# Three rotating row buffers, split transfers and shared transpose copies in the layer-norm passes of a transformer layer

**Profile.** One profiled execution on the slowest core, in us unless ns is written; L12 is line 12 of the kernel. 1 busy time (PEld: TensorE's weight loads), 2 busy tenths in 40 slices (PEclk: granted clock), 3 DMA queues, 4 the chain that ended last, 5 costly groups with the idle time before them and its releaser, 6 DMA issues.

```text
span 3530.5 us, 37069 instructions; the slowest of 8 cores (3512.7 to 3530.5 us)
## 1 busy us (share of the span) xinstructions
PE 2528.0 (72%) x12132; PEld 1239.2 (35%) x12132; DVE 1225.3 (35%) x1820; ACT 1318.1 (37%) x1397; POOL 284.0 (8%) x537
## 2 busy tenths in 40 slices
PE   2336767483755847787651299999999999999990
PEld 2223343342423424342211144444444444444440
DVE  4551112121211212222124453535353535353534
ACT  2223345444454544220002362626262626262612
POOL 0000111101101011000110010101010101010100
PEclk7557889786977979986985599999999999999995
DMA  4227985745738457001323462626262626262614
GB/s 115 95 90 205 258 256 142 230 151 183 207 138 252 146 188 213 3 4 30 42 41 107 129 211 76 210 77 206 80 204 83 203 84 200 87 197 90 197 36 178
DMA packets 128890, 498.17 MB, mean 141 GB/s; under 512 B 14832, under 2 KB 39408, under 8 KB 96960
## 3 DMA queue, kind: packets, MB, share of 16 engines
q1 hardware_dynamic: 54176, 327.25, 27.3%
q0 software_dynamic: 74528, 168.56, 19.7%
HBM read 512.46 MB, written 16.84 MB: 150 GB/s over the span
## 4 chain that ended last, share of the span: by engine, by line
PE 36%; DMA 20%; ACT 17%; DVE 16%; issue 10%; DVEq 1%; POOL 0%; ACTq 0%; SPq 0%; POOLq 0%
PE R L1418 36%; ACT arena_x L1418 6%; DMA arena_x<-DownR 5%; DMA arena_x<-GateL 5%; DVE arena_d L1418 4%; DVE arena_b L1418 3%; ACT qmC L1418 3%; DMA hbufB<-WoR 2%; DVE stats L1418 2%; ACT stripA L1418 2%; DVE stripB L1418 2%; ACT arena_d L1418 2%; ACT stripB L1418 2%; DMA wqkD<-WqL 2%; DMA arena_x<-x_spill 1%
## 5 line engine op out<-in xcount | busy, mean ns | idle before, releaser
L1418 PE MATMUL R<-arena_c,arena_d 128*128 128x512 bf16 (+3 forms) x4480 | 1013.0, 379 | 64.9 <-DVE arena_d L1418 31.5
L1418 PEld LDWEIGHTS R<-arena_c,arena_d 128*128 128x128 bf16 x4480 | 437.6, 99 | 616.1 <-issue 121.3
L1418 ACT ACTIVATE arena_x<-arena_x 128x2048 f32<-128x2048 f32 x192 | 366.3, 1908 | 460.8 <-DMA arena_x<-UpL 185.2
L1418 PE MATMUL R<-arena_b,arena_d 128*128 128x512 bf16 x2048 | 451.7, 384 | 16.9 <-DVE arena_d L1418 16.9
L1418 ACT ACTIVATE arena_d<-arena_x,s_up 128x1024 bf16<-128x1024 f32 x128 | 146.4, 1144 | 613.3 <-DVE arena_d L1418 597.0
L1418 PE MATMUL R<-ident_b,arena_x 128*128 128x128 f32 x512 | 124.6, 420 | 334.8 <-ACT arena_x L1418 310.9
L1418 PEld LDWEIGHTS R<-arena_b,arena_d 128*128 128x128 bf16 x2048 | 202.0, 99 | 266.6 <-issue 31.8
L1418 PE MATMUL R<-stripA,ones 128*128 128x512 bf16 x192 | 58.9, 365 | 274.1 <-ACT stripA L1418 273.1
L1418 DVE TENSOR_TENSOR R<-R,arena_d 128x128 f32<-128x128 f32 x256 | 75.8, 299 | 491.2 <-PE R L1418 487.9
L1418 PE MATMUL R<-arena_d,arena_a 128*128 128x256 bf16 x2048 | 227.0, 274 | 25.0 <-DMA arena_d<-WvR 25.0
L1418 DVE CAST arena_d<-R 128x256 bf16<-128x256 f32 (+1 forms) x192 | 98.7, 514 | 373.6 <-PE R L1418 373.6
(11 more groups left out here) (133 smaller groups left out, 2624.6 us busy)
## 6 DMA issues: line engine op xcount, KB each, us to landing
arena_x<-UpL SPq DMA_DIRECT2D x64, 1024.0 KB, 7.7
arena_x<-GateL SPq DMA_DIRECT2D x64, 1024.0 KB, 6.2
arena_x<-DownR SPq DMA_DIRECT2D x64, 1024.0 KB, 6.4
arena_x<-UpL SPq DMA_DIRECT2D x128, 512.0 KB, 4.8
arena_x<-GateL POOLq DMA_DIRECT2D x128, 512.0 KB, 4.6
arena_x<-DownR POOLq DMA_DIRECT2D x128, 512.0 KB, 6.0
arena_x<-xs SPq DMA_DIRECT2D x16, 1024.0 KB, 5.8
arena_x<-xq SPq DMA_DIRECT2D x16, 1024.0 KB, 6.0
```

The costliest lines, as they stand in the source:

```text
L1418: ins = getattr(eng, m)(*a, **k)
```

**Old kernel.**

| | us |
|---|---|
| median of 3 runs | 3534.9 |
| range of the runs | 3534.53 to 3683.66 |
| the profiled execution's own time | 3532.04 |
| its span, slowest core (core 5) | 3530.5 |
| PE busy in the span | 2528.0 (72%) |
| ACT busy | 1318.1 (37%) |
| DVE busy | 1225.3 (35%) |
| POOL busy | 284.0 (8%) |

**Reference program.**

```python
x = x + layernorm(attn(layernorm(x)))   # q,k,v,o projections; scores times a tril mask, then softmax
x = x + layernorm(ffn(layernorm(x)))    # ternary-quantised W_up, W_gate, W_down
# ternary: scale = mean(|W|); clip(round(W/scale), -1, 1) * scale
# ffn: hidden = silu(x @ up.T) * (x @ gate.T); hidden @ down.T
```

**Patch.** A third row buffer `xtC`, with its own small statistics, is laid over the last third of the arena and linked to what lies there. All three normalising passes rotate through three buffers. Each row tile is loaded as two halves, from SyncE and from GpSimd, and the stores of the second and the final pass are split likewise. Of the four copies of transposed groups, the second and the fourth go to ScalarE.

```diff
+    xtC = alias_at(arena_x_h, "xtC", (128, p.D), F32, delta=8 * p.D)
+    for _b in (fsDnA, fsDnB, hbufA, hbufB, wqkA, wqkB, wqkC, wqkD):
+        link_pair(xtC, _b)
...
-        def dma_in(engname, dst, dst_ap, src_ap, deps=()):
-            q = qof(dst, "i")
+        def dma_in(engname, dst, dst_ap, src_ap, deps=(), tag="i"):
+            q = qof(dst, tag)
             @sec(engname)
             def _(e, w):
                 w.wait(*deps)
                 dst.wr(w)
                 tok = q.inc(e.dma_start(out=dst_ap, in_=src_ap))
                 dst.note_write(tok)
...
+        def load_xtile(xt, src_ap):
+            hD = p.D // 2
+            dma_in("sync", xt, xt.ap[:, 0:hD], src_ap[:, 0:hD])
+            dma_in("gpsimd", xt, xt.ap[:, hD:p.D], src_ap[:, hD:p.D], tag="i2")
...
-                @sec("vector")
-                def _(v, w, grp=grp, nj=nj, trb=trb):
...
+                if grp % 2 == 0:
+                    @sec("vector")
+                    def _(v, w, grp=grp, nj=nj, trb=trb):
...
+                else:
+                    @sec("scalar")
+                    def _(sc, w, grp=grp, nj=nj, trb=trb):
+                        trb.rd(w)
+                        dstT.wr(w)
+                        dst = dstT.ap.rearrange("p (c t) -> p c t", c=p.DC)
+                        tk = eA.inc(sc.activation(
+                            dst[:, grp * 4:grp * 4 + nj, t0:t0 + 128],
+                            trb.ap.rearrange("p (j t) -> p j t", j=4)[:, 0:nj, :],
+                            AF.Identity))
...
+        xrot = [(xtA, mvA, rstdA), (xtB, mvB, rstdB), (xtC, mvC, rstdC)]
...
-                xt = xtA if i % 2 == 0 else xtB
-                mv = mvA if i % 2 == 0 else mvB
-                rstd = rstdA if i % 2 == 0 else rstdB
+                xt, mv, rstd = xrot[i % 3]
...
-                dma_in("sync", xt, xt.ap[:, :], src[t0:t0 + 128, :])
+                load_xtile(xt, src[t0:t0 + 128, :])
...
-                dma_in("sync", xt, xt.ap[:, :],
-                       x1_spill[qk * 128:(qk + 1) * 128, :])
+                xt, mv, rstd = xrot[qk % 3]
+                load_xtile(xt, x1_spill[qk * 128:(qk + 1) * 128, :])
...
-                dma_store("sync", out_d[qk * 128:(qk + 1) * 128, :],
-                          xt, xt.ap[:, :])
+                dma_store("sync", out_d[qk * 128:(qk + 1) * 128, 0:p.D // 2],
+                          xt, xt.ap[:, 0:p.D // 2])
+                dma_store("gpsimd", out_d[qk * 128:(qk + 1) * 128, p.D // 2:p.D],
+                          xt, xt.ap[:, p.D // 2:p.D], tag="o2")
```

More of the change, by code:

```diff
@@ L314, in build_program @@
     mvA = sb("mvA", (128, 2), F32)
+    mvC = sb("mvC", (128, 2), F32)
+    nmrC = sb("nmrC", (128, 1), F32)
+    rstdC = sb("rstdC", (128, 1), F32)
     mvB = sb("mvB", (128, 2), F32)
@@ L372, in qof @@
         if key not in dma_ctrs:
-            dma_ctrs[key] = Counter(nc, f"q{tag}{len(dma_ctrs)}", 16)
+            dma_ctrs[key] = Counter(nc, f"q{tag}.{len(dma_ctrs)}", 16)
         return dma_ctrs[key]
@@ L416, in _, with dma_store @@
                 dst.note_write(tok)
-        def dma_store(engname, dst_ap, src, src_ap):
-            q = qof(src, "o")
+        def dma_store(engname, dst_ap, src, src_ap, tag="o"):
+            q = qof(src, tag)
             @sec(engname)
@@ L500, in emit_normalize @@
         def emit_normalize(src_buf, src_ap_fn, mv, rstd, dst_buf, dst_ap):
-            nmr = nmrA if rstd is rstdA else nmrB
+            nmr = nmrA if rstd is rstdA else (nmrB if rstd is rstdB else nmrC)
             @sec("vector")
@@ L548, in _ @@
                     ident_b.note_read(tk)
-                @sec("vector")
-                def _(v, w, grp=grp, nj=nj, trb=trb):
[L552 to L559, removed]
+                if grp % 2 == 0:
[4 more added lines that the diff above has]
+                        dst = dstT.ap.rearrange("p (c t) -> p c t", c=p.DC)
+                        tk = eV.inc(v.tensor_copy(
+                            dst[:, grp * 4:grp * 4 + nj, t0:t0 + 128],
+                            trb.ap.rearrange("p (j t) -> p j t", j=4)[:, 0:nj, :]))
+                        trb.note_read(tk)
+                        dstT.note_write(tk)
+                else:
+                    @sec("scalar")
+                    def _(sc, w, grp=grp, nj=nj, trb=trb):
+                        trb.rd(w)
+                        dstT.wr(w)
+                        dst = dstT.ap.rearrange("p (c t) -> p c t", c=p.DC)
+                        tk = eA.inc(sc.activation(
+                            dst[:, grp * 4:grp * 4 + nj, t0:t0 + 128],
+                            trb.ap.rearrange("p (j t) -> p j t", j=4)[:, 0:nj, :],
+                            AF.Identity))
+                        trb.note_read(tk)
+                        dstT.note_write(tk)
+        xrot = [(xtA, mvA, rstdA), (xtB, mvB, rstdB), (xtC, mvC, rstdC)]
         def emit_ln1():
@@ L1126, in emit_x1_ln2 @@
             for qk in range(p.QT):
[L1127 to L1130, removed]
+                xt, mv, rstd = xrot[qk % 3]
+                load_xtile(xt, xq[qk * 128:(qk + 1) * 128, :])
                 emit_ln_stats(attn_out,
@@ L1146, in _ @@
                     attn_out.note_read(tk)
-                dma_store("sync", x1_spill[qk * 128:(qk + 1) * 128, :],
-                          xt, xt.ap[:, :])
+                dma_store("sync", x1_spill[qk * 128:(qk + 1) * 128, 0:p.D // 2],
+                          xt, xt.ap[:, 0:p.D // 2])
+                dma_store("gpsimd", x1_spill[qk * 128:(qk + 1) * 128, p.D // 2:p.D],
+                          xt, xt.ap[:, p.D // 2:p.D], tag="o2")
                 emit_ln_stats(xt, lambda xt=xt: xt.ap, mv, rstd, epsb)
@@ L1377, in emit_final @@
             for qk in range(p.TQ // 128):
-                xt = xtA if qk % 2 == 0 else xtB
-                mv = mvA if qk % 2 == 0 else mvB
-                rstd = rstdA if qk % 2 == 0 else rstdB
-                dma_in("sync", xt, xt.ap[:, :],
-                       x1_spill[qk * 128:(qk + 1) * 128, :])
+                xt, mv, rstd = xrot[qk % 3]
+                load_xtile(xt, x1_spill[qk * 128:(qk + 1) * 128, :])
                 emit_ln_stats(down_acc,
```

**After the run.** New time over old: 1.0091, so slower.

The changed kernel takes 3565.6 us (median of 10 runs, 3558.43 to 3785.41) against 3537.4 us before, run beside it (10 runs, 3522.53 to 3763.02). The ratio is 1.0091 with a 95% interval of 1.0073 to 1.0109: slower, by some 32 us.

The account below looks back on a forecast made before the run. The prediction saw the change acting in three chains, the two normalisations and the final pass, none limited by bandwidth alone. Its terms, -21 + 6 + 10 - 14 + 15, made -4 us: 3531 us, range 3502 to 3557.

Parts of the forecast that it names:

- the splitting: Row transfers cut in halves: plus 6 us in the first normalisation, 7 gained in the second, plus 15 in the final pass.
- half stores land sooner: Second normalisation: half stores of 512 KB take about 4.6 us instead of 5.46, gaining perhaps 0.9 us a tile, 7 in all.
- 7 from the copies: Second normalisation: the copy moved to ScalarE gives 8 times 0.92 us, or 7 us.
- The 4.6 us that it used: Second normalisation: time taken for a 512 KB half store to land, against 5.46 us for the whole store.
- the second half load waits for the first to land: Final pass: halves go one after the other, about 4.6 plus 4.4 us, 2.2 us more, seven times: plus 15 us.
- The next tile's statistics start after the third copy instead of the fourth: First normalisation: statistics come about 0.92 us sooner with the fourth copy on ScalarE; 23 tiles give back 21 us.
- 10 were charged: First projection weights: the third buffer lies on their buffers, so first loads can't begin before tile 23 is transposed: 10 us.
- 6 were charged: First normalisation: tile 0's second half queues on GpSimd behind the constants, delaying statistics, scalars and normalisation: plus 6 us.
- the third buffer brings nothing: First normalisation: the third buffer gains nothing more, since order, not loading, sets the pace.
- The case that it named for the other side: Serial halves of 6 us in the final pass (+37), full 15 us of weight loading, no half-store gain: about 3565 us.

**Why the prediction was wrong: split transfers cost 46 us where 14 were charged.**

**The main cause.** The change is slower, 1.0091 of before (1.0073 to 1.0109), because it cuts each row transfer in halves and hands the second half to GpSimd's queue. With loads and stores whole again on SyncE and everything else of the change kept, the kernel took 0.9959 of before (0.9938 to 0.998). By stages, the final pass went from 107.0 to 84.9 us; the stretch from the second normalisation to the final pass, which holds the unchanged feed-forward stage, from 1611.5 to 1590.8; and the time to the first projection from 274.5 to 271.5. That is 22, 21 and 3 us, 46 together, or 1.3% of the time, as far apart as the two ratios are. The prediction had charged the splitting with 15 us in the final pass and 6 in the first normalisation and credited it with 7 in the second: 14 in all.

The halves as such are the smaller part. With all halves issued from SyncE, stores ahead of loads and no wait between the two halves of a load, the stretch and the final pass together took 1686.8 us, against 1718.5 in the change and 1675.7 with whole rows. So of the 43 us in these two stages some 32 go with GpSimd's queue and the wait between the halves, and 11 remain with the halves alone. That kernel ran once, in 3531.8 us beside 3553.4 for the kernel before.

**The step that failed: half stores land sooner.** The prediction counted 14 us of gain in the second normalisation, 7 from the copies and 7 from stores of half the size. The stretch lost 13 us instead. The copies did give their 7 (1598.4 us before, 1590.8 with whole transfers). But the half store on GpSimd landed after 7.3 us, the half on SyncE after 3.7; the whole store had taken 5.4, and the normalisation, which writes the same buffer, waits for the later half. What had kept the whole store short was its place: the next tile's load stood behind it in SyncE's queue. On GpSimd the second half has no place ahead of that load. With both half stores on SyncE, ahead of the load, the stage took 19.5 us a tile against 22.2, and the stretch 1586.9 us. GpSimd's half stores are not slow by themselves: in the final pass, where GpSimd stores a half of each tile too, they took 6.2 us beside the next load and 3.6 after the last tile, where no load follows. So it was the load beside the store that made it late, and not the halving; VectorE's statistics, which also run beside it, did not hold up its first packet where the load was issued a little later than the store. Nor did halving gain much where it did no harm: 19.5 us a tile with both halves on SyncE against 19.7 with whole rows is 0.2 us, where the prediction had 0.9. The 4.6 us that it used was a median of 512 KB loads that GpSimd issued in another stage; in this kernel the landing depended on what else was in flight.

The Trainium skill, "DMA: Bandwidth & Descriptors", states under "Issuing engines are not separate DMA queues" that transfers started by different engines run on the same 16 DMA engines and interleave, so that starting them from several saves only issue time; its "Queues, rings and completion order" has each DMA engine taking turns between the queues it has work for. That starting them from several brings no speed agrees with the runs, and they go further: here it was not neutral but cost 2.5 us a tile (22.2 against 19.7 with whole transfers). Turns from the start are not what the trace shows: in a tile of the final pass where load and half store were issued together, GpSimd's queue moved nothing for 3.5 us, while SyncE's moved 0.86 of its 1.05 MB; with no load beside it, GpSimd's first packet came after 1.7 us. Why it starts later beside the load stays open.

**The term that was too small: the final pass.** The prediction said that the second half load waits for the first to land and charged 9.0 us for the two instead of 6.7, 15 us over seven tiles. The mechanism is right, and the landings nearly so (4.71 and 3.90 us in one tile). The pass lost 23.3 us. What was missing is GpSimd's issue between the halves (0.48 us a tile in the chain), landings somewhat longer in other tiles, and the split last store. And the wait is only part of the price: with the halves free of each other, on two queues, the pass still took 97.6 us, so that the wait is 9.4 us of the loss. With all halves on SyncE, in the order in which whole rows go, it took 98.2 us against 84.9: there 13 us come from having two transfers in place of one. The last load starts later (1.8 us after the addition instead of 0.5) and lands later (7.77 us after its issue instead of 6.86). That the pass takes about as long with the halves on two queues as on one doesn't show that the second queue costs it nothing, because the stores changed queues as well. How much of the 13 us is the split stores and how much the split loads was not separated.

**What was right and what didn't count.** The next tile's statistics start after the third copy instead of the fourth: a tile of the first normalisation takes 10.3 us (statistics at 29.48 and 39.82) instead of 11.2. With the ScalarE copies as the only change the first projection began at 264.6 us instead of 283.6: 19 us, where 21 were predicted. The third buffer took 7 of these back (271.5 us with it; 10 were charged) and the split transfers 3 (274.5; 6 were charged). The first projection so began 9 us sooner, where the prediction's terms make 5. That the third buffer brings nothing was right. Its price did not show in the whole time: 0.9958 of before with two buffers, 0.9959 with three, though intervals of some 8 us to either side don't exclude 7 us. In one execution of each the second normalisation began at the same time, 1835 us. Projections and attention, which lie between, have other waits that may take up such a lead; which one does was not isolated.

**The range.** The prediction gave 3531 us and 3502 to 3557. The half stores alone were off by 28 us (7 of gain predicted, 21 of loss measured against whole transfers), more than the 26 us that the range left above. The case that it named for the other side, serial halves and no gain from the half stores, ended at 3565 us, the time that came. This agreement is luck: that case had 37 us of loss in the final pass, where 23 came, and no loss from the half stores, where 21 came.

**What to carry to other kernels.**

Cutting a transfer in two for two issuing engines brought nothing here: it added issues, whoever waited for the tile waited for the later half, and that half landed after 7.5 us, where the whole row took 6.9. When a short store is on a chain, its place among the other transfers counts: with the next load behind it in one queue a half store landed in 4.4 us, beside the load on another queue in 7.3. Before splitting, ask which transfer the chain needs first and put that one ahead. A helper that waits for all earlier writes of a buffer makes two halves of one load serial, and freeing them of that wait repaired only 9 of 23 us. Of this change the part worth keeping is the copies on ScalarE, 0.4%.

**What the runs showed of the hardware that was not expected.**

ScalarE copies 128x512 float32 from PSUM to bf16 in 0.60 us and VectorE in 0.69, so the handed-over copy is no slower there. The same 512 KB store issued by GpSimd landed in 3.6 us with only its other half beside it, in 6.2 us beside the next load of the final pass, and in 7.3 us beside that of the second normalisation. Two 512 KB stores issued one behind the other from SyncE landed in a median of 4.4 us each around the second normalisation, while the 512 KB load behind them took 6.4 us. And the last of two 512 KB half loads in flight together landed after 7.5 us, with 6.9 us for a whole 1 MB row.
